# A down product of a mixture of experts in five matmuls instead of six

## The diff under test

The contraction of 192 is cut into 128 and 64 instead of 96 and 96. The first 128 rows take three matmuls, as before. The last 64 rows of the weights are loaded twice, to partitions 0 to 63 and 64 to 127, and `h` gets its last 64 columns twice, so that its second transpose has them on both halves of the partitions. The copy on the upper half is then replaced by its rest, in place. One matmul over 128 partitions thus gives high by high and rest by high of these 64 rows, and a second one, with the rests of the weights, gives high by rest (and rest by rest). `h` is written by two instructions without the interleaved order, the rests of the turned `h` by two, and the down weights come by three loads.

```diff
-    IH = I // 2
+    IB = I - P
+    HW = P + 2 * IB
...
-        h_both = sb("h", [P, 2 * I])
-        h = [h_both[:, i * I:(i + 1) * I] for i in range(2)]
+        h_both = sb("h", [P, 2 * HW])
+        h = [h_both[:, i * HW:(i + 1) * HW] for i in range(2)]
...
-        hT_hi = sb("hT_hi", [IH, 2 * P], F32R); hT_lo = sb("hT_lo", [IH, 2 * P], F32R)
+        hT_hi = sb("hT_hi", [P, 2 * P], F32R); hT_lo = sb("hT_lo", [P, P], F32R)
-        w_dn = sb("w_dn", [IH, 2 * WD_W])
+        w_dn = sb("w_dn", [P, 2 * WD_W])
...
-        dn_hi, dn_lo = (t[0:IH, :, :, :].rearrange("p a c s -> p (a c s)") for t in kT)
+        dn_hi, dn_lo = (t[:, :, :, :].rearrange("p a c s -> p (a c s)") for t in kT)
...
-                sp.dma_start(w_dn[:, slot * WD_W:(slot + 1) * WD_W],
-                             w_down[one].rearrange("o (p c) n -> p (o c n)", p=IH)).then_inc(w_in, 16)
-                sp.wait_ge(w_in, (e + 1) * 48)
+                down = w_down[one].rearrange("o r n -> (o r) n")
+                at = slot * WD_W
+                sp.dma_start(w_dn[:, at:at + D], down[0:P, :]).then_inc(w_in, 16)
+                for half in (slice(0, IB), slice(IB, P)):
+                    sp.dma_start(w_dn[half, at + D:at + 2 * D], down[P:I, :]).then_inc(w_in, 16)
+                sp.wait_ge(w_in, (e + 1) * 80)
...
-                    m = pe.transpose(hT_ps[0:IH, c * P:(c + 1) * P], h[p][:, c * IH:(c + 1) * IH], ident[:, :])
+                    m = pe.transpose(hT_ps[:, c * P:(c + 1) * P], h[p][:, c * P:(c + 1) * P], ident[:, :])
...
-                for c in range(2):
-                    for w in (dn_hi, dn_lo):
-                        pe.matmul(y_ps[p], hT_hi[:, c * P:(c + 1) * P], slot_of(w, c * D, off, D),
-                                  start=(c == 0 and w is dn_hi), stop=False)
+                for w in (dn_hi, dn_lo):
+                    pe.matmul(y_ps[p], hT_hi[:, 0:P], slot_of(w, 0, off, D), start=(w is dn_hi), stop=False)
                 pe.wait_ge(ht_ready, i + 1)
-                for c in range(2):
-                    m = pe.matmul(y_ps[p], hT_lo[:, c * P:(c + 1) * P], slot_of(dn_hi, c * D, off, D),
-                                  start=False, stop=(c == 1))
+                pe.matmul(y_ps[p], hT_lo[:, :], slot_of(dn_hi, 0, off, D), start=False, stop=False)
+                for w in (dn_hi, dn_lo):
+                    m = pe.matmul(y_ps[p], hT_hi[:, P:2 * P], slot_of(w, D, off, D), start=False, stop=(w is dn_lo))
                 m.then_inc(y_full, 1)
...
-                dve.scalar_tensor_tensor(out=h_both[:, bass.ds(p * I, I)].rearrange("p (c r) -> p r c", c=2),
-                                         in0=silu_g[:, bass.ds(p * I, I)].rearrange("p (r c) -> p r c", c=2),
-                                         scalar=w_tok[:, bass.ds(p, 1)],
-                                         in1=s_max_both[:, bass.ds(p * (2 * S) + I, I)].rearrange("p (r c) -> p r c", c=2),
-                                         op0=ALU.mult, op1=ALU.mult).then_inc(h_ready, 1)
+                for at, start, width in ((0, 0, I), (I, P, IB)):
+                    m = dve.scalar_tensor_tensor(out=h_both[:, bass.ds(p * HW + at, width)],
+                                                 in0=silu_g[:, bass.ds(p * I + start, width)],
+                                                 scalar=w_tok[:, bass.ds(p, 1)],
+                                                 in1=s_max_both[:, bass.ds(p * (2 * S) + (I + start), width)],
+                                                 op0=ALU.mult, op1=ALU.mult)
+                m.then_inc(h_ready, 1)
...
-                dve.tensor_copy(hT_hi[:, :], hT_ps[0:IH, 0:2 * P]).then_inc(hthi_ready, 1)
+                dve.tensor_copy(hT_hi[:, :], hT_ps[:, 0:2 * P]).then_inc(hthi_ready, 1)
                 dve.wait_ge(hthi_ready, i + 1)
-                dve.tensor_tensor(hT_lo[:, :], hT_ps[0:IH, 0:2 * P], hT_hi[:, :].bitcast(F32),
+                dve.tensor_tensor(hT_lo[:, :], hT_ps[:, 0:P], hT_hi[:, 0:P].bitcast(F32), ALU.subtract)
+                dve.tensor_tensor(hT_hi[IB:P, P:2 * P], hT_ps[IB:P, P:2 * P], hT_hi[IB:P, P:2 * P].bitcast(F32),
                                   ALU.subtract).then_inc(ht_ready, 1)
```

More of the change, by code:

```diff
@@ L52, in flamingo_block @@
     assert GU_W <= SLOT and WD_W <= SLOT
+    assert HW == 2 * P
     assert D == 512 and SC == 2 and B == 8 and STK == 64 and G == 4 and E == 32
```

## The program it belongs to

```python
logits = x @ router_w.T
probs = softmax(logits)
rw, sel = top_k(probs, 8)
rw = rw / sum(rw)
def body(acc, (e, wg, wu, wd)):            # wg, wu: 512 x 192; wd: 192 x 512
    w_e = sum(where(sel == e, rw, 0))
    h = silu(x @ wg) * (x @ wu)
    return acc + h @ wd * w_e[:, None]
...
x = x + tanh(g_ffn[0]) * ffn(layernorm(x))
```

## Baseline

| | us |
|---|---|
| median of three runs | 1124.09 (1122.62 to 1125.69) |
| profiled execution, its own time | 1125.93 |
| its span in the trace | 1124.2 |
| TensorE matmuls busy (PE) | 970.8, 86% |
| VectorE busy (DVE) | 732.8, 65% |
| ScalarE busy (ACT) | 551.6, 49% |
| GpSimd busy (POOL) | 609.7, 54% |

### Its profile

The page is one execution under the profiler, slowest core; times in us unless marked ns, Lnnn a source line. Parts: engine busy times, 40 slices in busy tenths (PEclk is TensorE's granted clock), DMA queues, the critical chain, the costliest instruction groups (busy, mean ns, idle before and its releaser), DMA issues.

```text
span 1124.2 us, 27397 instructions
## 1 busy us (share of the span) xinstructions
PE 970.8 (86%) x6188; PEld 804.3 (72%) x6189; DVE 732.8 (65%) x1834; ACT 551.6 (49%) x1249; POOL 609.7 (54%) x569
## 2 busy tenths in 40 slices
PE   4799796988879773179999999999999999999991
PEld 4566574656657342169899989898989988999881
DVE  7777876777776625346667676676767677666651
ACT  4578574756756451024445444454444454444430
POOL 5220334435453446546667666666666666666661
PEclk9798897989888885589999999999999999999996
DMA  3202202020110103248888988898898988888676
GB/s 111 74 2 64 84 20 67 20 63 22 40 60 3 42 21 100 75 120 186 178 187 184 215 205 174 202 184 210 167 214 171 211 203 178 197 180 175 126 117 176
DMA packets 62589, 141.27 MB, mean 126 GB/s; under 512 B 12080, under 2 KB 14640, under 8 KB 62416
## 3 DMA queue, kind: packets, MB, share of 16 engines
q0 software_dynamic: 36928, 79.56, 36.6%
q1 hardware_dynamic: 25616, 61.19, 17.1%
HBM read 92.37 MB, written 52.00 MB: 128 GB/s over the span
## 4 chain that ended last, share of the span: by engine, by line
PE 55%; POOL 2%; issue 1%; DMA 1%; DVE 0%; ACT 0%; POOLq 0%; ACTq 0%
PE s_exp L881 12%; PE s_max L856 9%; PE s_max L865 9%; PE s_max L860 9%; PE s_exp L885 6%; PE t_ps L842 6%; PE o_ps L848 3%; POOL places L520 2%; DMA acc<-q_stage,add_idx 0%; PE tq_ps L833 0%; DMA probs<-expert_rows,tile_tokens 0%; DMA token_of<-places 0%; POOL acc L575 0%; ACT xT_hi L1019 0%; PE tk_ps L828 0%
## 5 line engine op out<-in xcount | busy, mean ns | idle before, releaser
L575 POOL DMA_INDIRECT acc<-q_stage,add_idx x144 | 238.1, 1654 | 132.2 <-DMA acc<-q_stage,add_idx 58.0
L572 POOL DMA_INDIRECT probs<-expert_rows,gather_idx x142 | 170.2, 1199 | 79.5 <-issue 46.0
L1136 DVE TENSOR_REDUCE maxima<-s_max 128x2 f32<-128x512 f32 x240 | 156.5, 687 | 47.5 <-PE s_max L671 36.8
L943 ACT ACTIVATE probs<-s_exp 128x512 f32<-128x512 f32 x256 | 144.3, 608 | 65.4 <-PE s_exp L688 64.0
L1023 ACT ACTIVATE silu_g<-s_max (+1 forms) x145 | 48.0, 331 | 252.6 <-PE s_max L865 252.6
L881 PE MATMUL s_exp<-kT,hT_hi 96*128 x576 | 169.6, 416 | 0.1
L1412 DVE TENSOR_TENSOR xT_lo<-t_ps,xT_hi 128x512 fp32r<-128x512 f32 x146 | 100.8, 690 | 104.3 <-ACT xT_hi L1019 104.3
L520 POOL DMA_INDIRECT places<-token_of_row,place x128 | 125.4, 979 | 49.6 <-issue 37.0
L865 PE MATMUL s_max<-qT,xT_lo 128*128 (+1 forms) x580 | 138.7, 361 | 0.0
L688 PE MATMUL s_exp<-qT,kT 128*128 128x512 f32 x256 | 113.1, 491 | 22.6 <-DMA qT<-maxT 15.2
L856 PE MATMUL s_max<-qT,xT_hi 128*128 (+1 forms) x580 | 128.3, 343 | 1.2 <-ACT xT_hi L1019 1.0
(11 more groups left out here) (180 smaller groups left out, 1601.8 us busy)
## 6 DMA issues: line engine op xcount, KB each, us to landing
w_gu<-in_L_ffn_w_gate SPq DMA_DIRECT2D x32, 384.0 KB
w_gu<-in_L_ffn_w_up SPq DMA_DIRECT2D x32, 384.0 KB
w_dn<-in_L_ffn_w_down SPq DMA_DIRECT2D x32, 384.0 KB
expert_rows<-rows_sb SPq DMA_DIRECT2D x8, 544.0 KB, 2.8
x_in<-in_x SPq DMA_DIRECT2D x8, 512.0 KB, 4.9
x_res<-in_x SPq DMA_DIRECT2D x8, 512.0 KB, 4.5
acc<-x SPq DMA_DIRECT2D x8, 512.0 KB, 3.3
out<-acc SPq DMA_DIRECT2D x8, 512.0 KB, 8.1
```

Of the source, the lines that this page charges most:

```text
L572: pool.indirect_dma_start(xg[slot], None, rows_d, bass.IndirectOffsetOnAxis(tokens.bitcast(U32), 0)).then_inc(x_got[slot], 16)
L575: pool.indirect_dma_start(acc_d, bass.IndirectOffsetOnAxis(tokens.bitcast(U32), 0), y[slot], None, compute_op=ALU.add).then_inc(y_sent[slo ...
L943: act.activation(probs[j % 2][:, c, half * 2 * S:(half + 1) * 2 * S], s_exp[half], ACT.Exp, scale=SCORE_SCALE).then_inc(sexp_free, 1)
L1136: dve.tensor_reduce(maxima[:, c, 4 * j + 2 * i:4 * j + 2 * i + 2], banks[u % len(banks)][:, :].rearrange("p (a s) -> p a s", a=2), AX.X, A ...
```

## Expected

The prediction took each tile's loop through the other engines, beside TensorE, to bound the expert stage. From 1124 us it took 10 for the kept slack and added 4 for stalls: 1118 us, between 1098 and 1143.

## On the chip

Change in run time: +1.5%.

The changed kernel takes 1138.04 us (1135.20 to 1140.32) against 1123.36 us: 1.0149 times as long, 95% interval 1.0117 to 1.0181. It is slower by 14.7 us. The granted TensorE clock in the expert stage was 1.00 in both profiled executions, the level of 2.4 GHz, so the clock plays no part.

A forecast was written before the change was run, and what follows sets the result against it.

The forecast's parts named there:

- Removing a matmul is worth far less than its 36 us: Down product: five matmuls instead of six give 0.25 us a tile, 36 us only if TensorE alone set the pace.
- the slack: Between the end of h and its transposes' loads: 0.27 and 0.08 us in two tiles, about 0.17 on average, all keepable.
- `h` in two instructions ends 0.1 us later: Product h, split in two: 0.42 us at 192 columns, perhaps 0.65 for both against 0.57, so some 0.1 us later.
- the 0.07 us a tile that the prediction kept: Expert-stage tiles: slack of 0.17 us less 0.1 us for the later h, a gain of 10 us in all.
- The rival by which the old `h` is dear for another reason than its order: Product h: 192 columns still 0.57 us, 64 another 0.28, h 0.25 us later, to 1142 us; chance of slower 0.32.
- Stalls by the two subtractions, 4 us in the tiles with weight splits: Rests of h: two subtractions, wanted after two matmuls instead of four, stall tiles where VectorE splits weights, some 4 us.
- TensorE issues almost without a pause: Expert stage, 144 tiles of about 4.1 us: TensorE hardly pauses, so a matmul taken out ought to show.
- The second load of 64 rows of weights stays hidden: Down weights: the second load of 64 rows should stay hidden; no time was added for it.

## Afterwards

### Why the prediction was wrong: TensorE's own instructions stood behind the later wait

The forecast was 1118 us, a gain of 6 us; the change cost 14.7 us, at 1138.04 us.

**The main cause.** Once in four tiles TensorE's program loads a register with the slot addresses of the next four tiles. In program order that load stands between a down product and the next gate and up, behind the down product's wait for the rests of `h`. After the change that wait ends later and the load starts later still behind it, so that it no longer ends about when the next rows are ready, but stands bare, with nothing to hide it. With this load moved ahead of the down product and nothing else changed, the changed kernel fell from 1138.04 to 1126.66 us (1.0149 and 1.0050 times the kernel before, with intervals that do not overlap): 11.4 of the 14.7 us. The same move left the kernel before where it was, at 1122.20 us (1122.43 without it).

Two kinds of tiles are named below. A tile lasts from its first weight load of gate and up to the next one's. Fourth tiles are those at whose end this load stands; split tiles are those in which VectorE starts on the rests of an expert's down weights.

The load can be read in the trace, by asking for its source line. In the changed kernel, the whole run (operation, count: ns min/median/max, first and last start):

```profile
L903 PEldq FUSED_REGOPS  x73: 46/151/156, 486.4 to 1109.9; - x73
L903 PEldq TENSOR_LOAD <-lists x37: 296/302/497, 486.0 to 1109.6; - x37
L903 PEldq SEQ_ASSERT  x37: 18/18/18, 486.6 to 1110.1; - x37
```

302 ns for the load, 46 and 151 for the register operations about it and 18 for the assertion behind it: 0.52 us of TensorE's sequencer ahead of the next product. The Trainium skill, page "DMA: Bandwidth & Descriptors", section "Latency and other measured facts", gives a floor of about 600 ns for a `tensor_load`, and says that the compiler unrolls four times by default to spread it; here the 296 to 497 ns measured are below that figure. This kernel's own loop makes one load for four tiles, and so only every fourth tile was slow.

One such tile of the changed kernel, in the timeline, and the sequencer's instructions of two lines in the same stretch, 892 (the last two matmuls of the down product) and 903 (the load):

```profile
816.35 0.29 DVE L1440 TENSOR_TENSOR hT_hi<-o_ps,hT_hi 64x128 fp32r<-64x128 f32 x1
...
816.72 0.59 ACT L1025 CAST xT_hi<-t_ps 128x512 fp32r<-128x512 f32 x1
816.76 0.19 PEld L890 LDWEIGHTS s_exp<-kT,hT_lo 128*128 128x128 f32 x1
...
816.99 0.42 PEld L892 LDWEIGHTS s_exp<-kT,hT_hi 128*128 128x128 f32 x2
...
818.30 0.65 PEld L864 LDWEIGHTS s_max<-qT,xT_hi 128*128 128x128 f32 x4 [0.89 <-issue]
```

```profile
L892 PEldq FUSED_REGOPS  x1: 46/46/46, 816.7 to 816.7; - x1
L892 PEldq ALU_OP  x1: 32/32/32, 816.8 to 816.8; - x1
L903 PEldq FUSED_REGOPS  x2: 46/98/151, 816.9 to 817.6; - x2
L903 PEldq TENSOR_LOAD <-lists x1: 497/497/497, 817.0 to 817.0; - x1
L903 PEldq SEQ_ASSERT  x1: 18/18/18, 817.8 to 817.8; - x1
```

The rests end at 816.64, the load's instructions run from 816.9 to 817.8, the addresses follow, and gate and up starts at 818.30, although its rows were ready at 817.31 (816.72 + 0.59, the cast of `xT_hi`). The same place in the kernel before, where lines 881 and 885 are the down product and 897 the load:

```profile
874.08 0.42 DVE L1431 TENSOR_TENSOR hT_lo<-o_ps,hT_hi 96x256 fp32r<-96x256 f32 x1
...
874.49 1.18 PE L881 MATMUL s_exp<-kT,hT_hi 96*128 x4
...
874.82 0.58 ACT L1019 CAST xT_hi<-t_ps 128x512 fp32r<-128x512 f32 x1
...
875.28 0.42 PEld L885 LDWEIGHTS s_exp<-kT,hT_lo 96*128 96x128 f32 x2
...
875.97 0.65 PEld L856 LDWEIGHTS s_max<-qT,xT_hi 128*128 128x128 f32 x4 [0.27 <-issue]
```

```profile
L881 PEldq ALU_OP  x3: 32/32/32, 874.1 to 874.5; - x3
L881 PEldq FUSED_REGOPS  x1: 46/46/46, 874.3 to 874.3; - x1
L897 PEldq TENSOR_LOAD <-lists x1: 565/565/565, 874.7 to 874.7; - x1
```

The load was as long there (0.57 us), but it ran at 874.7, 0.18 us behind the end of the rests (874.50), while TensorE was still at the first four matmuls of the down product, and ended about when the rows became ready (875.40). Over all fourth tiles:

| fourth tiles, mean us | before | after | after, load moved |
|---|---|---|---|
| end of the rests to gate and up | 1.30 | 1.46 | 0.93 |
| high part of the rows to gate and up | 0.52 | 0.92 | 0.39 |

In the other tiles the second row is 0.36 to 0.42 us, before and after. So gate and up of a fourth tile was 0.13 us later behind its rows than that of another tile before the change, and 0.52 later after it.

Two delays make up the difference, read from the same tiles. The rests ended 0.46 us behind the copy of `h`'s high part before and 0.63 us after, for VectorE makes them by two subtractions. And the load started 0.16 us behind the end of the rests before and 0.39 us after (medians of 36): the change also moved two address operations, those of the last two matmuls' weights, behind the wait, as line 892 shows above, while those of line 881 were done before the rests were. The load itself was a little shorter after the change (0.31 us on average, 0.37 before), which with the later start gives the 1.46 us in place of 1.30. That a third matmul stands behind the wait is not the reason: with the wait put one matmul later the value was still 1.45 us.

**Removing a matmul is worth far less than its 36 us: right, but the slack was too large.** The prediction took 0.25 us a tile from TensorE and held that only the slack between the end of `h` and its transposes, 0.17 us on average in two tiles, could be gained, which is 24 us. With the last matmul left out of the kernel before and nothing else touched, the gain was 13 us, 0.09 us a tile. The two tiles were not typical: over 142 tiles of the kernel before, the transposes started 0.10 us behind `h` on average, and 0.05 us at the least. Beside the loop through `h`, the start of gate and up holds the tiles back: in the run without the matmul, weight loads waited 34.7 us there, some of it for the register load, and 12.5 us at the transposes of `h`.

**`h` in two instructions ends 0.1 us later: too dear.** The pair took 0.61 us where 0.65 was estimated and 0.57 is the old one. The two instructions were as long as estimated, 0.415 us (0.42) and 0.275 (0.285); contiguous order made up for most of the second one, and they overlapped by a little more than was allowed for. Ordinary tiles went from 4.15 to 4.09 us, close to the 0.07 us a tile that the prediction kept, but by luck: the slack and the cost of `h` were both too large, and the two errors cancelled. The rival by which the old `h` is dear for another reason than its order (192 columns still 0.57 us, and 64 more behind them) would have ended at 1142 us, near the measured time, but `h` is not where the time went.

**Stalls by the two subtractions, 4 us in the tiles with weight splits: the step that failed.** The prediction saw that the rests would be wanted earlier and come later, but priced this only where VectorE is overfull, and only as a stall of matmuls. Split tiles without the load did cost 3.2 us in all. The fourth tiles, of which it had nothing, cost 16.1 us (9.7 in the 29 that are not split, 6.4 in the 7 that are). It treated "TensorE issues almost without a pause" as if the engine's program were matmuls alone; the instructions between them, which are not counted as busy, had been hidden because they ended about when the next rows were ready, and the later wait took that away.

**The second load of 64 rows of weights stays hidden: right.** In the expert stage neither ScalarE nor VectorE sat idle ahead of its work on the loaded down weights, before or after.

**What is left with the load moved: 4.5 us.** With the load ahead of the down product in both kernels, the changed one took 1126.66 us and the other 1122.20 (the times come from two sets of runs, so 4.5 and the 11.4 us above add up to a little more than 14.7). The split tiles carry it: 4.58 against 4.31 us. With the second subtraction left out the changed kernel (load in its old place) fell to 1126.34 us, 11.7 us less. Both this and the moved load give the load time to hide, so the two gains need not add up; they were not run together. How much of the 4.5 us each of VectorE's added instructions has was not measured, and that VectorE is the reason is argued from the kind of tile, not shown.

### What to carry to other kernels

Before a matmul is taken out, list everything that the engine's program does between its last late wait and the next product, register loads and address arithmetic too, and compare it with what hides it. Address arithmetic of a matmul that is moved behind the wait moves with it. A load of a register belongs ahead of a wait that comes late, where work already handed out covers it: here that move was free in one kernel and worth 11.4 us in the other. And when engines turn in a loop of nearly equal lengths, the removal of work from one of them is worth only the slack of the others, here 13 of 36 us.

### What the runs showed of the hardware

- A register load on TensorE's queue took 296 to 497 ns in the changed kernel, with a median of 302, and about 0.52 us with the operations around it; in the kernel before it took 297 to 888 ns, with a median of 311. Standing behind a wait in program order, it started 0.16 us behind the end of the rests in the one kernel and, with two address operations ahead of it, 0.39 us in the other.
- The wider contraction cost the weight loads nothing: those of 96 x 128 took 188 and 189 ns on average (two lines of the program) in the kernel before, those of 128 x 128 187 to 189 in the one after. The Trainium skill, page "TensorE: Matmul & The Clock Gate", section "Step-by-step: what each phase is for", says that the time of a weight load goes by the columns and not by the rows; these rows agree.
- One product of two tensors with a scalar over 192 columns took 0.57 us in the interleaved order, and the two contiguous ones of 192 and 64 columns took 0.415 and 0.275 us each, and 0.61 us together.
